# Four narrow self-attentions of an eight-core decoder: value products in 32-column tiles, one zero-padded key tile per head

## The chip, the cores and the metric

The kernel runs on the 8 cores of one Trainium2 chip, one program on each. The batch has four sequences of 512 tokens; two cores share a sequence, compute the same thing up to the last layer, and there take half of the tokens each. Nothing is exchanged between cores. The metric is the time on the device in microseconds (us) of the slowest core, the median of the runs.

## The reference

A decoder of four layers on x (4 x 512 x 128), each layer a self-attention, a cross-attention on 77 context rows, and a feed-forward part. The change touches the four self-attentions whose heads are 8 wide (16 heads): those of layers 0 and 1, and the two of layer 2.

```python
# layer 0: causal; ALiBi adds slope(head) * (key position - query position) to the scores
# layer 1: all keys; scores * alpha(head) + beta(head); gamma(head) and v * (1 + ka) on the value side
attn = softmax(q @ k.T / sqrt(8) ...)          # 16 heads, 512 x 512
# layer 2, twice: "g" keys and values through a 32-wide latent, causal; "l" a window of 32 tokens
def qk_norm(x):
    return x * jax.lax.rsqrt(jnp.mean(x * x, axis=-1, keepdims=True) + EPS)
q, k = (rope(q, BASE), rope(k, BASE))
q, k = (qk_norm(q), qk_norm(k))
k, v = (repeat_kv(k), repeat_kv(v))            # 4 key heads serve 16 query heads
probs = jax.nn.softmax(scores, axis=-1)
```

## The kernel before

The kernel is written with engine queues and semaphores by hand. Each of the 13 parts ("sublayers", list SUBLAYERS) is one block: all engines start it together and meet at its end. Weights of the next sublayer are loaded while one runs.

All attentions are of the class Attention. A sublayer begins with Norm: VectorE (DVE) takes mean and variance, writes the normalized rows xn (L593, L591 where it is the rms kind), TensorE (PE) turns them, and ScalarE (ACT) writes the features xt (L608, or L610 with a gain). GpSimd (POOL) meanwhile runs fill (L856): it clears q_heads (L861, L881) and v (L871) and sets the columns of ones in v.

For the narrow attentions q and k are projected, split in a rounded high and a low part (so that one pass of the rounded type gives nearly full precision), and "spread" (L957, L958, L966) into strips of 32 rows, one per head: three copies of the 8 features and rows for ALiBi, the mask, and the running maximum. q_heads holds a head's strip with zeros in the other 96 rows, so that one product of 128 rows against the keys of four heads picks one head.

For each head there are two passes of score products. First queries by keys (kind "score", L1347, with the mask added by L1350): DVE reduces each to its negated maximum (L1450). When the heads of a unit are done ("guard") the maxima are turned (L1366) and added to the queries (L1464). Then keys by queries (kind "expo", L1393, mask L1396): ACT takes the exponential into p (L1537). The value product (L1412) has 128 columns of v as its weights, all but 16 of them zero: 8 value columns for the head, and 8 ones for its sum, at places that differ by head, so that 8 heads add up in one PSUM bank. v and p are full float32. At the end the sums are lifted (L1515), inverted (L1486) and multiplied on, and the output projection (L1550) runs tile by tile. `plan` writes the order of all these steps out; every engine walks the same list.

The helper keep_warm (L501) issues products on zeros whose result nobody reads. Two lines of the plan put them beside the first units' scores:

```python
for u in range(len(self.units)):
    ...
            ev += [("warm",)] * (u < RAMP and not self.wide)     # RAMP = 2, two products each
```

In both attentions of layer 2 the plan is the same, with rope_tensor, rope_vector and rope_scalar ahead of it: rotation, squares, the mean over a head by a product (L1244), square root, and a reciprocal of 128 x 512 and 32 x 512 on DVE (L1270).

Of the kernel before, what the change touches and what calls it, by code (L numbers as in the profile page):

```python
# [98 lines left out]
def spreading():  # L99
# [4 lines left out]
    for name, copies in (("q_high", (0, 8)), ("q_low", (16,)), ("k_high", (0, 16)), ("k_low", (8,))):  # L104
# [7 lines left out]
    add = {n: np.zeros((2, HEADS, STRIP), np.float32) for n in ("q_alibi", "k_alibi", "q", "k")}  # L112
    add["q_alibi"][0, :, BY_KEY], add["q_alibi"][0, :, BY_KEY + 1] = -high, -low
    add["q_alibi"][1, :, BY_QUERY:BY_QUERY + 2] = 1
    add["k_alibi"][1, :, BY_KEY:BY_KEY + 2] = 1
    add["k_alibi"][0, :, BY_QUERY], add["k_alibi"][0, :, BY_QUERY + 1] = high, low
    add["q"][0, :, MASKED:MASKED + 2] = 1
    add["k"][0, :, BY_QUERY:BY_QUERY + 2] = 1
    for side in ("k_alibi", "k"):
        add[side][0, :, MAX_ROW] = 1  # L120
    for name, a in add.items():
        p.add("add_" + name, rows_by_chunk(a.reshape(2, -1)))
    p.add("one_and_position", rows_by_chunk(np.tile(np.stack([np.ones(N), np.arange(N)]).astype(np.float32), 4)))
    return p

# [82 lines left out]
def constants():  # L208
# [11 lines left out]
    p.add("mask_row", m.reshape(1, -1))  # L220

# [7 lines left out]
def packs(w):  # L229
# [38 lines left out]
    nothing, beta = np.zeros((1, 128), np.float32), row(f["L1_attn_beta"])  # L268
    p.add("beta_high", rows_by_chunk(strips(nothing, PLAIN, {BY_QUERY: beta})))
    p.add("beta_low", rows_by_chunk(strips(nothing, PLAIN, {BY_QUERY + 1: beta})))  # L270
# [32 lines left out]
    for kind, base, key in (("g", 1e6, "L2_attn_g"), ("l", 1e4, "L2_attn_l")):  # L303
# [9 lines left out]
        p.add("wk", wk)  # L313
        p.add("wk_swapped", swap_pairs(wk))
# [84 lines left out]
    "step_v", "alpha_ready", "beta_split", "rope_in", "variance", "deviation", "normed", "turned", "features", "ctx_ready", "filled", "ones_filled",  # L399
    "padded", "pair_projected", "ctx_rotated", "high", "low", "copied", "projected", "taken_v", "taken_s", "latent", "latent_kept", "rotated", "squared", "mean_square", "root",  # L400
# [1906 lines left out]
```

## Time and profile before

| | |
|---|---|
| median of 3 runs | 1203.01 us (1199.91 to 1210.74) |
| profiled execution, slowest core | span 1198.1 us; the other seven 1191.0 to 1196.4 us |
| TensorE matmul busy | 85% of the span |
| VectorE, ScalarE, GpSimd busy | 60%, 43%, 8% |
| the four changed sublayers | 128.2 + 152.8 + 140.0 + 103.8 = 524.8 us |

A span runs from the first to the last instruction of the profiled execution; the time of a run also holds what lies around it. Rows of the profile name the line of the kernel, the engine, the operation, what is written and read, and the shape. PE is TensorE's matmul, PEld its weight load. Matmuls overlap in the rows, since each is shown from its start to the end that the profile models: their ends, or the starts of a repeating pattern, tell the pace.

### The profile page before, as it was taken

The page shows a single profiled execution, that of the slowest core. Times are in us where ns is not written, and L with a number is a line of the kernel's source. Part 1 is how long each engine was busy: PE and PEld are TensorE (multiplying, and loading weights), DVE is VectorE, ACT ScalarE, POOL GpSimd, SP SyncE. Part 2 cuts the span into 40 slices and gives each one's busy share as a digit, 9 for nine tenths or more (in the row PEclk, how much of TensorE's full clock was granted, in tenths as well). Part 3 has the DMA queues.
Part 4 walks back from the last instruction along what each step waited for, and adds up shares of the span by engine and source line. Part 5 has one row for each costly group of instructions (what it writes and reads, how often), then busy time and mean ns, then how long its engine had stood idle before and what let it go on. Part 6 is the DMA issues. An engine that isn't in the chain of part 4 may idle for free. (4 is left out here: it accounts for less than half of the span.)

```text
span 1198.1 us, 13505 instructions; the slowest of 8 cores (1191.0 to 1198.1 us)
## 1 busy us (share of the span) xinstructions
PE 1023.8 (85%) x4651; PEld 621.6 (52%) x4651; DVE 713.5 (60%) x1445; ACT 510.4 (43%) x1008; POOL 91.0 (8%) x84
## 2 busy tenths in 40 slices
PE   1799978959999889989994899958978998889888
PEld 0466533634555345545652366526934555578557
DVE  3555478485663456677636666476556755587454
ACT  1234434314344547675431234312354653685342
POOL 3200030040000100000004000040000001000300
PEclk9899979786999999999997899978999998999899
DMA  3000010010000000000000000000000002000300
GB/s 108 1 1 1 1 74 27 1 70 1 1 1 1 21 0 1 1 1 1 1 28 27 1 1 1 24 23 1 1 8 0 1 1 101 1 2 1 149 1 5
DMA packets 3356, 20.61 MB, mean 17 GB/s; under 512 B 653, under 2 KB 1114, under 8 KB 2522
## 3 DMA queue, kind: packets, MB, share of 16 engines
q1 hardware_dynamic: 3290, 19.75, 4.7%
q8 instruction: 39, 0.64, 0.2%
q14 instruction: 27, 0.22, 0.1%
HBM read 19.62 MB, written 0.13 MB: 16 GB/s over the span
## 5 line engine op out<-in xcount | busy, mean ns | idle before, releaser
L1412 PE MATMUL ps<-p,v 128*128 128x512 f32 (+6 forms) x944 | 362.8, 480 | 3.3 <-DVE p L1476 3.3
L1537 ACT ACTIVATE p<-ps 128x512 f32<-128x512 f32 (+6 forms) x392 | 197.9, 508 | 332.3 <-PE ps L1396 157.3
L501 PE MATMUL ps<-idle,identity_b 128*128 128x512 bf16 x603 | 177.7, 412 | 13.2 <-PEq L1614 9.2
L1412 PEld LDWEIGHTS ps<-p,v 128*128 128x128 f32 x944 | 160.9, 194 | 38.1 <-DVE p L1476 9.7
L1450 DVE TENSOR_REDUCE guard_thin<-ps 128x1 f32<-128x512 f32 (+4 forms) x256 | 122.2, 495 | 90.9 <-PE ps L1350 63.4
L1393 PE MATMUL ps<-q_heads,k_parts 128*128 128x512 f32 (+4 forms) x288 | 152.1, 542 | 7.5 <-DVE q_heads L1464 6.5
L1486 DVE RECIPROCAL sums<-sums 128x128 f32<-128x128 f32 x86 | 81.5, 947 | 71.2 <-ACT sums L1515 70.5
L1388 PE MATMUL ps<-q_high,k_both 128*128 128x512 f32 (+4 forms) x184 | 109.0, 593 | 2.3 <-DVE q_low L1459 2.2
L1347 PE MATMUL ps<-k_parts,q_heads 128*128 128x512 f32 (+4 forms) x256 | 105.0, 425 | 0.7 <-DVE guard_thin L1450 0.3
L1450 DVE TENSOR_REDUCE guard_wide<-ps 128x1 f32<-128x512 f32 (+1 forms) x128 | 82.2, 655 | 18.3 <-PE ps L1347 12.5
L501 PEld LDWEIGHTS ps<-idle,identity_b 128*128 128x128 bf16 x603 | 54.3, 105 | 69.8 <-issue 42.7
L1393 PEld LDWEIGHTS ps<-q_heads,k_parts 128*128 128x128 f32 x288 | 55.6, 193 | 42.7 <-issue 17.4
L1347 PE MATMUL ps<-k_both,q_high 128*128 128x512 f32 (+1 forms) x128 | 65.7, 516 | 8.6 <-DVE guard_wide L1450 2.9
L619 PE MATMUL ps<-consts,xn 128*128 128x128 f32 x48 | 13.8, 383 | 62.7 <-DVE xn L593 49.9
L1347 PEld LDWEIGHTS ps<-k_parts,q_heads 128*128 128x128 f32 x256 | 52.1, 204 | 26.0 <-issue 19.5
L1390 PE MATMUL ps<-q_low,k_high 65*128 65x512 f32 (+4 forms) x184 | 65.6, 357 | 0.0
L1464 DVE TENSOR_TENSOR q_heads<-q_heads,ps 32x512 fp32r<-32x512 f32 (+1 forms) x80 | 50.4, 630 | 21.9 <-PE ps L1366 21.0
L861 POOL MEMSET q_heads<- 128x2048 f32 x6 | 10.8, 1804 | 676.4 <-POOLq L1614 338.8
L1213 DVE TENSOR_TENSOR k_both<-ps,k_both 64x512 fp32r<-64x512 f32 (+1 forms) x56 | 32.2, 574 | 31.5 <-ACT k_both L1180 30.6
L1388 PEld LDWEIGHTS ps<-q_high,k_both 128*128 128x128 f32 x184 | 35.8, 195 | 26.5 <-issue 19.7
L1390 PEld LDWEIGHTS ps<-q_low,k_high 65*128 65x128 f32 x184 | 35.6, 193 | 23.1 <-issue 23.1
L1020 DVE CAST q_heads<-ps 32x512 fp32r<-32x512 f32 (+1 forms) x48 | 30.5, 636 | 23.7 <-PE ps L966 23.3
(321 smaller groups left out, 1510.6 us busy)
## 6 DMA issues: line engine op xcount, KB each, us to landing
v<-in_L_ffn_gate_up SPq DMA_DIRECT2D x1, 2816.0 KB, 14.5
weights_odd<-in_L_ffn SPq DMA_DIRECT2D x1, 2135.0 KB, 8.7
weights_odd<-in_L_attn SPq DMA_DIRECT2D x1, 2113.0 KB, 8.4
weights_odd<-in_L_xattn SPq DMA_DIRECT2D x1, 2050.0 KB, 8.0
weights_odd<-in_L_ffn SPq DMA_DIRECT2D x1, 1540.0 KB, 8.2
weights_odd<-in_L_xattn SPq DMA_DIRECT2D x1, 1359.0 KB, 5.8
weights_even<-in_L_xattn SPq DMA_DIRECT2D x1, 832.5 KB, 4.3
weights_odd<-in_L_attn_g SPq DMA_DIRECT2D x1, 816.5 KB, 4.2
```

What stands on the lines that cost most here:

```text
L501: e.matmul(self.ps[:, bank, :], self.identity_b[:, :], self.idle[:, :], start=True, stop=True, skip_group_check=True)
L1020: last = copy(co.q_heads[r, qc:qc + self.nq], bank[r, 0:self.nq])
L1213: e.tensor_tensor(low, self.pair_source(kind)[rows, 0:n], high, ALU.subtract).then_inc(s["low"], 1)
L1347: last = e.matmul(bank[:, at:at + m], q[r, qc + qt * 128:qc + qt * 128 + 128], k[r, kc:kc + m], start=True, stop=mask is None, skip_group_ ...
L1388: e.matmul(bank, co.k_both[:, kc:kc + 128], co.q_high[:, qc:qc + m], start=True, stop=False, skip_group_check=True)
L1390: last = e.matmul(bank, co.k_high[0:65, kc:kc + 128], co.q_low[0:65, qc:qc + m], start=False, stop=mask is None, skip_group_check=True)
L1393: last = e.matmul(bank, co.k_parts[:, kc:kc + 128], co.q_heads[:, qc:qc + m], start=True, stop=mask is None, skip_group_check=True)
L1412: last = e.matmul(ps[:, VALUE_BANK + g % 2, first:first + m], co.v[0:keys, self.v_cols(pos, t)], co.p[0:keys, n % 4, place], start=opens a ...
L1450: last = e.tensor_reduce(g[:, qt:qt + 1], bank[:, i * LOCAL:i * LOCAL + m], AX.X, ALU.max, negate=True)
L1464: last = e.tensor_tensor(q, q.bitcast(F32), ps[r, TURN_BANK, 0:self.nq], ALU.add)
L1486: link(e.reciprocal(sums, sums))
L1537: e.activation(co.p[0:keys, n % 4, 0:m], bank, ACT.Exp, scale=self.scale).then_inc(s["probs"], 1)
```

## The change

The four sublayers leave Attention and become narrow_sublayer with the new class Narrow.

- Value products (L2203 of the new kernel): the weights are 32 columns of v_narrow (8 values, and ones), for one head; four heads write the four quarters of PSUM's partitions, each at its own column tile of the array. v and p stay float32.
- Keys: the spread writes the four heads of a chunk into one tile of 128 rows, and each head gets its own padded copy k_pads, which is that tile times a column of zeros and ones. In layers 0 and 1 DVE and ACT write two each for the first four heads, ACT all twelve of the rest, from PSUM (L2232). In layer 2 there are only four, written by DVE. Queries of four heads are one tile, q_units.
- Layer 2 is "bounded": no score pass, no maximum and no guard; the exponential is taken of the scores as they are. The norms of rope are found by rows: 80 values per row of tokens, squared, reduced and inverted, then spread out and turned (L2021, L2026).
- GpSimd clears nothing in these sublayers; v_narrow and guard_narrow are set once, in the first block. In layer 2 it copies the keys' roots (L2099).
- The maximum is reduced over two PSUM banks at a time; the value banks are lifted once per four heads, turned, inverted by 16 values per row (L2305), scaled, and turned back before the output projection.
- Fillers: 3 products before the first score, 1 after each score of the first unit, 4 at the end, none later.
- The two narrow cross-attentions stay in Attention. The one of layer 3 now also clears guard_thin in its fill.
- Constants: "spreading" is smaller, "quadrants" (128 x 1536) is new, one more load and one more cast at the start. Semaphores are shared among kinds of sublayers.

```diff
@@ class Narrow (new), the parts the prediction speaks of
+    def unit_steps(self, u):
+        unit = self.units[u]
+        if self.pattern == "full":
+            return [((h, kt, 0, 0),) for kt in range(NT) for h in unit]
+        if self.pattern == "causal" and not self.bounded:
+            return ([((h, 0, 0, 0),) for h in unit] + [((h, 1, 0, 0), (h, 3, 0, 384)) for h in unit]
+                    + [((h, 2, 0, 0),) for h in unit])
...
+            elif kind == "value":
+                r = x[1]
+                c, kt = self.rounds[r]
+                e.wait_ge(s["probs"], self.round_after[r] + 1)
...
+                for j in range(4):
+                    h = 4 * c + j
+                    n, at = self.place[(h, kt)]
+                    last = e.matmul(ps[32 * j:32 * j + 32, self.value_banks[c % 2], first:first + wide],
+                                    self.value_tile(h, kt), self.probs(n)[:, at:at + wide], start=r % NT == 0,
+                                    stop=r % NT == NT - 1, skip_group_check=True, tile_position=(0, 32 * j))
+                last.then_inc(s["valued"], 1)
...
+    def attend_scalar(self, e):
+        ...
+                if side == "q":
+                    e.activation(self.q_unit(self.chunk_units(c)[0]), ps[:, MISC_BANK, :], ACT.Copy)\
+                        .then_inc(s["q_kept_s"], 1)
+                else:
+                    if c == 3:
+                        e.wait_ge(s["expo"], self.first_expo[self.chunk_units(1)[0]])
+                    for h in range(4 * c, 4 * c + 4):
+                        e.activation(self.pad(h), ps[:, MISC_BANK, :], ACT.Copy,
+                                     scale=co.c("quad_columns")[:, 2 + h % 4:3 + h % 4]).then_inc(s["pads_s"], 1)
...
+    def gpsimd(self, e):
+        if self.rope:
+            e.wait_ge(s["q_roots_spread"], 1)
+            for t in range(NT):
+                ...
@@ fill
         if not self.wide:
+            if not self.relu:
+                e.memset(co.guard_thin[:, :, :, :], 0.0)
             e.memset(co.q_heads[:, 0:4 * N].bitcast(F32), 0.0).then_inc(s["padded"], 1)
@@ SUBLAYERS
-    ("L0_attn", 0, dict(wide=False, pattern="causal", scale=8 ** -0.5, alibi=True, norm={})),
+    ("L0_attn", 0, dict(narrow=True, pattern="causal", scale=8 ** -0.5, alibi=True, norm={})),
...
-    ("L1_attn", 3, dict(wide=False, alpha=True, value_scale=True, norm={})),
+    ("L1_attn", 3, dict(narrow=True, alpha=True, value_scale=True, norm={})),
...
-    ("L2_attn_g", 6, dict(wide=False, pattern="causal", scale=8 ** -0.5, grouped=True, rope=True, latent=True,
+    ("L2_attn_g", 6, dict(narrow=True, pattern="causal", scale=8 ** -0.5, bounded=True, rope=True, latent=True,
                           norm=dict(again=RMS_EPS), keep_h=True)),
-    ("L2_attn_l", 6, dict(wide=False, pattern="local", scale=8 ** -0.5, grouped=True, rope=True,
+    ("L2_attn_l", 6, dict(narrow=True, pattern="local", scale=8 ** -0.5, bounded=True, rope=True,
                           norm=dict(kind="rms"), add_h=True)),
```

How the order moves, at three places. GpSimd's queue, from the end of the first stage to the first cross-attention, before:

```order
14 L1622 UNCONDITIONAL_BRANCH
15 L2245 ISA
16 L861 MEMSET q_heads 128x2048
17 L871 MEMSET v 128x8320
18 L878 MEMSET v 128x8x8 x8
19 L881 MEMSET q_heads 128x2048 x3
20 L1614 UNCONDITIONAL_BRANCH
```

and now (ISA is the clearing of semaphores):

```order
15 L2361 UNCONDITIONAL_BRANCH
16 L3076 ISA
17 L2353 UNCONDITIONAL_BRANCH
18 L2450 UNCONDITIONAL_BRANCH
19 L3076 ISA
20 L923 MEMSET q_heads 128x2048
```

The clears of layer 0's self-attention (rows 16 to 19) are gone; those of the cross-attention (L923) stay. TensorE's queue in the middle of layer 1's self-attention, before (L1393 expo, L1347 score, L1412 value of one head and key tile):

```order
740 L1393 MATMUL ps<-q_heads,k_parts 128x512
741 L1347 MATMUL ps<-k_parts,q_heads 128x512
742 L1412 MATMUL ps<-p,v 128x512
743 L1393 MATMUL ps<-q_heads,k_parts 128x512
744 L1347 MATMUL ps<-k_parts,q_heads 128x512
745 L1412 MATMUL ps<-p,v 128x512
```

and now (L2181 expo, L2149 two scores of a pair, L2160 guard, L2203 the values of four heads for one key tile):

```order
564 L2149 MATMUL ps<-k_pads,q_units 128x512 x2
565 L2203 MATMUL ps<-v,v_narrow 32x512 x4
566 L2181 MATMUL ps<-q_units,k_pads 128x512
567 L2149 MATMUL ps<-k_pads,q_units 128x512 x2
568 L2181 MATMUL ps<-q_units,k_pads 128x512
569 L2160 MATMUL ps<-quads,guard_narrow 128x128 x4
570 L2203 MATMUL ps<-v,v_narrow 32x512 x4
571 L2181 MATMUL ps<-q_units,k_pads 128x512
```

Value products stood one by one between score products of the whole array; now they come in rounds of four, with no other product between them. ScalarE's queue in layer 1's self-attention after its first exponentials, before:

```order
148 L1090 ACTIVATE k_parts<-ps 128x512
149 L1537 ACTIVATE p<-ps 128x512 x6
150 L1090 ACTIVATE q_heads<-ps 32x512 x2
151 L1537 ACTIVATE p<-ps 128x512 x2
152 L1090 ACTIVATE k_parts<-ps 128x512
153 L1537 ACTIVATE p<-ps 128x512 x14
```

and now (L2247 exponential):

```order
99 L2247 ACTIVATE v<-ps 128x512
100 L2226 ACTIVATE q_units<-ps 128x512
101 L2232 ACTIVATE k_pads<-ps,consts 128x512 x4
102 L2247 ACTIVATE v<-ps 128x512 x14
103 L2226 ACTIVATE q_units<-ps 128x512
104 L2232 ACTIVATE k_pads<-ps,consts 128x512 x4
```

Where one or two copies stood between exponentials, five now stand in a row.

## Rows read from the trace of the kernel before

**Rows 1.** Windows, the changed sublayers: stretch, length, busy (count) PE PEld DVE ACT POOL, clock

```profile
21.20:149.40 128.20, 114.91 (x563) 68.63 (x563) 70.08 (x120) 43.10 (x92) 14.79 (x13) 0.97 0.01 4
251.50:404.30 152.80, 135.86 (x512) 73.70 (x513) 88.65 (x152) 58.32 (x103) 14.79 (x13) 0.90 0.04 14
635.70:775.70 140.00, 119.19 (x581) 67.36 (x582) 83.00 (x142) 44.31 (x95) 14.79 (x13) 0.91 0.02 7
775.70:879.50 103.80, 83.24 (x547) 61.62 (x548) 68.72 (x136) 29.25 (x62) 14.79 (x13) 0.88 0.04 14
```

**Rows 2.** Timeline (start, duration), heads of L1_attn, L0_ffn, L2_attn_g, L0_attn, L2_attn_l

```profile
253.63 7.06 POOL L871 MEMSET v<- 128x8320 f32 x1
254.26 12.62 DVE L593 TENSOR_SCALAR xn<-x,mv,small 128x128 f32<-128x128 f32 x4
...
267.60 0.60 ACT L608 ACTIVATE xt<-ps 128x512 f32<-128x512 f32 x1 [13.58 <-PE ps L619]
...
206.83 1.12 DVE L593 TENSOR_SCALAR xn<-x,mv,small 128x128 f32<-128x128 f32 x4
...
208.36 0.60 ACT L608 ACTIVATE xt<-ps 128x512 f32<-128x512 f32 x1 [0.27 <-PE ps L619]
...
638.82 6.06 DVE L580 TENSOR_SCALAR small<-small 128x4 f32<-128x4 f32 x1
645.56 5.99 DVE L586 TENSOR_SCALAR h<-x,mv,small 128x128 f32<-128x128 f32 x4
...
653.15 0.69 ACT L610 ACTIVATE xt<-ps,weights_odd 128x512 f32<-128x512 f32 x1 [8.03 <-PE ps L619]
...
37.24 0.60 ACT L608 ACTIVATE xt<-ps 128x512 f32<-128x512 f32 x1 [12.06 <-PE ps L619]
...
791.74 0.69 ACT L610 ACTIVATE xt<-ps,weights_even 128x512 f32<-128x512 f32 x1 [13.58 <-PE ps L619]
```

**Rows 3.** Line L1393 in each changed sublayer: count, ns, first to last start

```profile
L1393 PE MATMUL ps<-q_heads,k_parts x64: 362/526/692, 57.4 to 139.4; 128*128 128x512 f32 x16, 128*128 128x384 f32 x16, 128*128 128x256 f32 x16, 128*128 128x128 f32 x16
L1393 PE MATMUL ps<-q_heads,k_parts x64: 473/796/988, 291.5 to 392.8; 128*128 128x512 f32 x64
L1393 PE MATMUL ps<-q_heads,k_parts x64: 362/526/692, 686.8 to 766.3; 128*128 128x512 f32 x16, 128*128 128x384 f32 x16, 128*128 128x256 f32 x16, 128*128 128x128 f32 x16
L1393 PE MATMUL ps<-q_heads,k_parts x64: 305/320/425, 821.0 to 869.7; 128*128 128x160 f32 x48, 128*128 128x128 f32 x16
```

**Rows 4.** Timeline, TensorE, L1_attn, one repeat of its pattern

```profile
331.98 1.02 PE L1412 MATMUL ps<-p,v 128*128 128x512 f32 x2
332.44 0.79 PE L1393 MATMUL ps<-q_heads,k_parts 128*128 128x512 f32 x1
333.07 0.39 PE L1347 MATMUL ps<-k_parts,q_heads 128*128 128x512 f32 x1
333.30 1.02 PE L1412 MATMUL ps<-p,v 128*128 128x512 f32 x2
```

**Rows 5.** Timeline, TensorE, L0_attn, a score and its mask

```profile
92.34 0.47 PE L1347 MATMUL ps<-k_parts,q_heads 128*128 128x512 f32 x1
92.66 0.23 PE L1350 MATMUL ps<-causal_b,identity_b 128*128 128x128 bf16 x1
```

**Rows 6.** Timeline, TensorE, L2_attn_l, products of 160 columns

```profile
851.25 0.32 PE L1393 MATMUL ps<-q_heads,k_parts 128*128 128x160 f32 x1
...
851.45 0.32 PE L1393 MATMUL ps<-q_heads,k_parts 128*128 128x160 f32 x1
```

**Rows 7.** Groups by line in L1_attn: busy, mean ns, idle before

```profile
L1450 DVE TENSOR_REDUCE guard_thin<-ps 128x1 f32<-128x512 f32 x64 | 43.8, 691 | 26.0 <-PE ps L1347 25.7
L1537 ACT ACTIVATE p<-ps 128x512 f32<-128x512 f32 x64 | 38.1, 597 | 61.1 <-PE ps L1393 61.1
```

**Rows 8.** Timeline, TensorE, start of L1_attn, eight fillers

```profile
251.53 1.89 PE L501 MATMUL ps<-idle,identity_b 128*128 128x512 bf16 x8 [1.88 <-PEq L2072]
```

**Rows 9.** Line L893: a product with 32 columns of weights

```profile
L893 PE MATMUL ps<-xt,weights_odd x2: 1057/1058/1059, 653.9 to 654.7; 128*32 128x512 f32 x2
```

More of the change, by code:

```diff
@@ L127, in by_head, with quadrant_columns @@
+    p.add("identity_r", np.eye(128, dtype=np.float32))
+    return p
+def quadrant_columns():
+    q, head = np.arange(128) // 32, np.arange(128) % 32 // 8
+    a, b = (q == 1).astype(np.float32), np.where(q == 1, -1, q != 3).astype(np.float32)
+    return np.stack([a, b] + [(head == j).astype(np.float32) for j in range(4)], 1)
 def by_head(w, order):
@@ L468, in __init__ @@
         self.consts_made = ctx.enter_context(nc.semaphore("consts_made"))
-        self.loop_sems = ([s for half in self.sets for s in half.values()]
-                          + list(self.loaded.values()) + [self.x_loaded])
     @contextmanager
@@ L958, in project @@
             e.matmul(bank, co.spread(f"spread_{side}_low")[r, :], low[r, 0:self.nq], start=False, stop=False)
-            if self.alpha and side == "q":
-                e.wait_ge(s["beta_split"], 2)
-                one = co.spread("one_and_position")[32 * c:32 * c + 1, :]
-                for part in range(2):
-                    e.matmul(bank, co.beta_parts[32 * c:32 * c + 1, part * 128:part * 128 + 128], one,
-                             start=False, stop=False)
             r = slice(32 * c, 32 * c + 2)
-            last = e.matmul(bank, co.spread("add_" + side + ("_alibi" if self.alibi else ""))[r, :],
-                            co.spread("one_and_position")[r, 0:self.nq], start=False, stop=True)
+            last = e.matmul(bank, co.spread("add_" + side)[r, :],
+                            co.quad("line_one_and_position")[r, 0:self.nq], start=False, stop=True)
         elif kind == "kc":
@@ new lines, in narrow_sublayer, with _ @@
+def narrow_sublayer(core, load_next, clear, key, number, norm, narrow, keep_h=False, add_h=False, **kinds):
+    sub = Sublayer(core, key, number)
+    s, w = sub.s, sub.w
+    at = Narrow(sub, **kinds)
+    nm = Norm(sub, next_table=None if at.rope or at.value_scale else ACT.Exp, gain=w("g") if "g" in sub.at else None,
+              keep=core.h if keep_h else None, source=core.h if add_h else core.x, **norm)
+    into = core.h if keep_h or add_h else core.x
+    with core.nc.Block() as block:
+        @block.sync
+        def _(sp):
+            load_next(sp)
+            if at.value_scale:
+                ka_sync(sub, sp)
+        @block.gpsimd
+        def _(pool):
+            clear(pool)
+            at.gpsimd(pool)
+        @block.vector
+        def _(dve):
+            link = chained(dve, s["step_v"])
+            dve.wait_ge(core.loaded[key], 16)
+            nm.vector(dve, link)
+            at.project_vector(dve, link)
+            at.attend_vector(dve, link)
+            at.output_vector(dve, link, into)
+            if add_h:
+                flat = lambda a: a[:, :, :].rearrange("p i d -> p (i d)")
+                dve.tensor_tensor(flat(core.x), flat(core.x), flat(core.h), ALU.add).then_inc(s["added"], 1)
+        @block.scalar
+        def _(act):
+            act.wait_ge(core.loaded[key], 16)
+            nm.scalar(act)
+            at.project_scalar(act)
+            at.attend_scalar(act)
+            core.load_table(act, ACT.Sqrt, 2 * number + 1)
+        @block.tensor
+        def _(pe):
+            pe.wait_ge(core.loaded[key], 16)
+            nm.tensor(pe)
+            at.project_tensor(pe)
+            at.attend_tensor(pe)
+            at.output_tensor(pe)
@@ L2242, in clear @@
             def clear(pool):
-                nums = [x.num for x in core.sets[(number + 1) % 2].values()]
+                nums = core.set_nums[(number + 1) % 2]
                 assert nums == list(range(nums[0], nums[-1] + 1))
```

715 lines of the change are left out of this document (680 added, 35 removed).

## The prediction

> **What bounds the kernel now.** I first cut the span at the starts of the sublayers and asked for busy times by stretch. The four changed sublayers take 524.8 of the 1198.1 us, with TensorE busy for 80 to 90% of each and VectorE for 55 to 66% [rows 1]. Everything else stays as it is, apart from two small things named below. Then I read each of the four in three pieces: the head (from its start to the features xt), the preparation (from xt to the first expo product, L1393), and the rest (the loop over heads and the output).
>
> In the head VectorE ends last: four scalings of 128 columns take 12.62 us in L1_attn and 1.12 us in L0_ffn [rows 2]. What differs is GpSimd, which is clearing v for 7.06 us at the time, and then the rest of q_heads. In the rest TensorE ends last. Its pattern in L1_attn repeats after 1.32 us (331.98 to 333.30), and the ends in those rows split it into 0.23 for the expo, 0.23 for the score and 0.86 for the value product [rows 4]. A value product is two instructions of the full array in float32, and it alone is 64 x 0.86 = 55 us there.
>
> **Part by part.** *Head.* With no clears on GpSimd the scalings should take what they do in L0_ffn. xt starts 16.1 us into L1_attn, 16.0 into L0_attn and L2_attn_l, and 3.6 into L0_ffn [rows 1, 2]: 12.5 + 12.4 + 12.1 us (the rms kind has two small steps more). In L2_attn_g L580 falls from 6.06 to about 0.2 and L586 from 5.99 to about 1.1, so 10.8. Sum 48 us. Next after that is TensorE's projection, which hangs on xt alone. Bounds 40 and 52.
>
> *Preparation.* Now 20.2 (L0_attn), 23.9 (L1_attn), 33.7 and 29.3 us [rows 2, 3]. Layers 0 and 1: one spread more (three slow products, 1.3 us), but the first guard waits for four paired reductions instead of eight with two fillers after each. I take 18.7 and 21, a gain of 4. Layer 2: no scores, no guard, and no reciprocals of 512 columns. The new chain: float32 products at the lower clock, of which L893 shows 0.8 us for each of two instructions at 512 columns [rows 9]: rows of q 1.7, rows of k 0.5, both q products 3.3, both k products 1.7 to 3.3, so 7.2 to 8.8. Then VectorE, at about 0.65 for 512 columns (691 ns is the nearest row [rows 7]): rotation of k, two scalings by the roots, low part, merging, four padded keys, 11 steps, 7.2; and 0.6 for ScalarE's rounding between. That makes 15.8, and 17.5 with the latent step: gains of 13.5 and 16.2. GpSimd's copies of the roots (L2099) come while VectorE rotates; their price isn't in the trace. The head shows how much it can cost when both work, so up to 5 us each. Sum 34 us, bounds 20 and 42.
>
> *Value products.* All four together: 64 products of 512 columns in L1_attn (55.0 us), 1280 columns per head in L0_attn and L2_attn_g (2.5 x 0.86 x 16 = 34.4 each), 608 in L2_attn_l (16.3). Sum 140 us. That 32 columns of weights make a product no shorter by itself is seen in L893 [rows 9]. So everything depends on how far four of them overlap, which no row shows. Bounds: no overlap, gain 0; four abreast, gain 105. Each head's product is two instructions, and both go to the same column tile. If TensorE starts them in the order of the queue, the second instruction of head j has to follow the first, and only it can run beside the first of head j+1. A round is then five slots instead of eight: gain 3/8, 52.5 us. I take this.
>
> The Trainium skill, page "TensorE: Matmul & The Clock Gate", section "Part 3: Packing small matmuls — row/col tiling", says that matmuls start and end strictly in program order; by it the five slots hold, and no row here shows it.
>
> *Changing between whole array and tiles.* 64 rounds. A product of 160 columns lasts 0.32 from start to end, while it adds 0.12 to the pace (0.20 with its mask of 0.08 [rows 5, 6]); the 0.20 between is what a pipeline that has to run empty could cost, twice per round. Bounds 0 and 26; I take 0.25 per round, a loss of 16.
>
> The Trainium skill, page "TensorEngine Tiling (Array Packing)", section "Key Properties", says that a change of the tiling mode drains TensorE; without it this term would be 0.
>
> *Fillers.* In the loop 32 fillers stood in three sublayers and 16 in the fourth (RAMP): 112 x 1.89/8 [rows 8], 26 us. They lay on TensorE's path, since it ended last.
>
> *Scores of layer 2.* 14 heads fall inside the loop. L2_attn_g: 2.5 x 0.23 + 4 masks x 0.08 = 0.9 per head [rows 4, 5], 12.5; L2_attn_l: 4 x 0.20 [rows 6], 11.2; guards' turns and the keys' spreads, some 8. Sum 32. What is late next is TensorE again (expo and values), with ScalarE at about half its time.
>
> *Padded keys on ScalarE.* In layers 0 and 1 five copies of 512 columns (about 0.6 each, as L1537 [rows 7]) stand in one block, three times; before, three copies were spread out. Behind them are exponentials, and behind those the expo product after next on TensorE, whose queue waits in order. A block of 3 us is about twice a step of the loop. I take 1 us per block: a loss of 6 over both sublayers. Bounds 0 and 14.
>
> *Output.* Reciprocals of 16 values in place of 128, but two turns more: gain 4, bounds 0 and 8. *Elsewhere:* one more load and cast at the start, and a clear of guard_thin ahead of q_heads in L3_xattn, on which VectorE's scalings may wait: a loss of 2.
>
> The sum: 48 + 34 + 52.5 - 16 + 26 + 32 - 6 + 4 - 2 = 172.5. Of the profiled execution 1198.1 - 172.5 = 1025.6 is left. The median lies 4.9 above that span, which would give 1030. A count from the other side (each new loop as the sum of its products, without the idle that the loops carry now) comes out some 10 to 15 us lower. I forecast **1025 us**.
>
> **Rivals.** *Four abreast.* If both instructions of all four heads overlap, values take a quarter: another 52.5 us, minus what then ends last. In L1_attn ScalarE has 38.1 + 9 + 2.4 and VectorE 28 double reductions of 1.22 (twice 512 columns at the rate of L1450 [rows 7]) plus guards, about 50 us each, beside TensorE's 52: some 7 us are lost to that. About 978. The Trainium skill's same Part 3 gives a 2.38-fold gain for three column tiles; this is the case in which that holds for float32 pairs too. Against it: nothing lets one pair's second instruction be overtaken.
>
> *No overlap at all.* Then the values keep their 140 us: 1025 + 52.5, 1078. For it: L893 is as slow as a wide product [rows 9], so a narrow one uses the engine for as long.
>
> *Slower than before.* Tiled products could neither overlap nor be pipelined: each of the 512 instructions would show the 0.20 of its run-through, and as much again for weights that can't come in beside a running product. 1078 + 512 x 0.40 = 1283. The point from which it decides: more than 0.24 us per instruction. Against it: in the pattern of L1_attn [rows 4] products follow each other without any such gap.
>
> *The change doesn't do what it says:* the heads stay long because something else than the clears held VectorE. 1025 + 48 = 1073. Against it: L0_ffn has the same instructions at a tenth of the time.
>
> **How the numbers follow.** Five slots 0.50 (its own range 1000 to 1050, from the preparation's and ScalarE's bounds); four abreast 0.18; no overlap 0.20; heads stay long 0.04; slower 0.02; 0.06 for several stalls together, between 1050 and 1110. The range reaches from 955 to 1088 and so takes in the three large cases with most of their spread. The measurement can tell about 1% from no change. Faster by over 1% is everything but the last cases: 0.97; within 1% 0.01; slower 0.02.
>
> **What would show it.** Head: scalings of 1.1 us and xt at 3.6 us. Values: within a round the pace of the L2203 instructions; 0.43 x 5 = 2.2 us for a round of 512 columns, 0.9 if four abreast, 3.4 if none. Layer 2: first expo 16 to 18 us behind xt. ScalarE: after five copies a gap on TensorE of about 1 us. I would be wrong by most if the rounds' pace is another, or if TensorE, with fewer fillers, falls to the lower of its two clocks (1.2 instead of 2.4 GHz) inside the loops, where the four sublayers have 0.88 to 0.97 of full clock now [rows 1].

## The result, and the profile after

The changed kernel takes **1011.44 us** (median of 4 runs, 1008.63 to 1022.58), where the kernel before took 1206.88 in the same session (4 runs, 1199.91 to 1231.06): **0.841 of it, 95% interval 0.833 to 0.848**. Forecast were 1025, range 955 to 1088. The profiled execution took 1008.84 us; its slowest core has a span of 1007.1, the others 987.7 to 1005.0. In some executions of any kernel part of the cores are a few per cent slower, at a lower clock; in two profiled executions below (one tile, and fillers around the first guards) only the other cores are read, and the ratios of the first four experiments come out up to 2% too low, as all runs of the kernel before on that chip were slow in this way (1225.83 us at best). Against [rows 1] that span is 191.0 shorter, 183.1 of it in the four sublayers and 7.9 outside them. First those four whole, as windows of the trace after (stretch, length, busy with count of PE, PEld, DVE, ACT, POOL, then granted clock):

```profile
21.36:124.46 103.10, 91.76 (x520) 54.68 (x521) 40.42 (x76) 43.72 (x83) 0.00 (x0) 0.86 0.02 5
223.13:337.58 114.45, 97.81 (x464) 48.22 (x465) 57.62 (x107) 61.51 (x110) 0.00 (x0) 0.86 0.05 19
565.92:628.73 62.81, 58.26 (x379) 33.71 (x380) 20.72 (x61) 31.41 (x42) 0.99 (x4) 0.92 0.05 16
628.73:690.07 61.34, 55.98 (x369) 40.61 (x370) 19.56 (x55) 20.70 (x33) 1.00 (x4) 0.72 0.07 24
```

L0_attn went from 128.2 to 103.1 us, L1_attn from 152.8 to 114.5, L2_attn_g from 140.0 to 62.8, L2_attn_l from 103.8 to 61.3. The clock is lower than in [rows 1] in three of the four, in L2_attn_l by 0.16.

*Head and preparation.* The timeline of L1_attn (start, duration) answers to [rows 2], and line L2181, the expo products of each sublayer, to [rows 3]:

```profile
225.17 1.11 DVE L653 TENSOR_SCALAR xn<-x,mv,small 128x128 f32<-128x128 f32 x4
226.70 0.60 ACT L668 ACTIVATE xt<-ps 128x512 f32<-128x512 f32 x1 [1.78 <-PE ps L679]
```

```profile
L2181 PE MATMUL ps<-q_units,k_pads x64: 305/418/796, 45.3 to 114.2; 128*128 128x512 f32 x16, 128*128 128x384 f32 x16, 128*128 128x128 f32 x16, 128*128 128x256 f32 x16
L2181 PE MATMUL ps<-q_units,k_pads x64: 388/496/796, 244.7 to 327.2; 128*128 128x512 f32 x64
L2181 PE MATMUL ps<-q_units,k_pads x64: 305/422/796, 587.2 to 620.7; 128*128 128x512 f32 x16, 128*128 128x384 f32 x16, 128*128 128x128 f32 x16, 128*128 128x256 f32 x16
L2181 PE MATMUL ps<-q_units,k_pads x64: 307/482/502, 646.5 to 682.4; 128*128 128x160 f32 x48, 128*128 128x128 f32 x16
```

xt stands at 3.6 us in L1_attn, and at 4.0, 5.8 and 3.7 in the other three: 48.4 us less than before in sum. From xt to the first expo it takes 19.9, 18.0, 15.4 and 14.1 us, 39.7 less in sum.

*From the first expo product to the end of each sublayer,* windows of the kernel before and then of the changed one. This pair of tables is the one on which most of what follows rests:

```profile
57.40:149.40 92.00, 90.57 (x483) 56.74 (x483) 47.21 (x89) 36.98 (x79) 0.00 (x0) 1.00 0.00 1
291.40:404.30 112.90, 111.58 (x370) 61.35 (x371) 58.79 (x90) 47.21 (x80) 0.00 (x0) 0.97 0.00 1
686.80:775.70 88.90, 86.76 (x467) 53.93 (x468) 47.08 (x90) 35.19 (x76) 0.00 (x0) 1.00 0.00 1
821.00:879.50 58.50, 56.26 (x451) 49.58 (x452) 35.60 (x91) 20.88 (x45) 0.00 (x0) 1.00 0.00 1
```

```profile
45.23:124.46 79.23, 70.00 (x446) 42.79 (x447) 30.47 (x52) 37.59 (x73) 0.00 (x0) 0.89 0.00 1
244.69:337.58 92.89, 80.09 (x341) 38.38 (x342) 42.31 (x58) 51.32 (x92) 0.00 (x0) 0.85 0.00 1
587.18:628.73 41.55, 40.17 (x294) 24.03 (x295) 6.08 (x21) 24.62 (x30) 0.00 (x0) 0.88 0.01 1
646.52:690.07 43.55, 41.27 (x294) 31.87 (x295) 6.78 (x22) 14.73 (x23) 0.00 (x0) 0.61 0.00 1
```

352.3 us became 257.2, 95.1 less; the terms of my sum for this piece (52.5 - 16 + 26 + 32 - 6 + 4) make 92.5. But the loops before ran at the full clock with TensorE idle for 7.1 us of 352; the loops after have it idle for 25.7, and granted clocks of 0.89, 0.85, 0.88 and 0.61. Since the clock has two levels, 1.2 and 2.4 GHz, twice what is missing from 1 is the share of time at the lower one: 17, 28, 10 and 34 us, 89 in all, against 7 before.

*The value rounds.* TensorE in L1_attn, timeline (start, duration from first start to last end), where [rows 4] had one value product every 0.86:

```profile
297.25 1.06 PE L2203 MATMUL ps<-v,v_narrow 128*32 128x512 f32 x8
298.25 0.50 PE L2181 MATMUL ps<-q_units,k_pads 128*128 128x512 f32 x1
298.58 0.62 PE L2149 MATMUL ps<-k_pads,q_units 128*128 128x512 f32 x2
```

Eight instructions of 512 columns, two for each of four heads, are through in 1.06 us, and the next product starts 1.00 behind the first. Of the single records four start within 0.02 us of each other and the other four 0.45 us later. That is the 0.9 of "four abreast", not the 2.2 of five slots.

*Layer 2's loop.* TensorE in L2_attn_l; the same product and mask as in [rows 6]:

```profile
646.52 0.47 PE L2181 MATMUL ps<-q_units,k_pads 128*128 128x160 f32 x1 [1.03 <-issue]
646.79 0.36 PE L2185 MATMUL ps<-local_t_b,identity_b 128*128 128x160 bf16 x1
646.88 0.48 PE L2181 MATMUL ps<-q_units,k_pads 128*128 128x160 f32 x1
647.17 0.36 PE L2185 MATMUL ps<-local_t_b,identity_b 128*128 128x160 bf16 x1
647.26 0.48 PE L2181 MATMUL ps<-q_units,k_pads 128*128 128x160 f32 x1
...
669.54 0.79 PE L1853 MATMUL ps<-q_high,quads 32*128 32x512 f32 x1 [0.67 <-DVE o L2307]
```

A pair takes 0.37 us, where it takes 0.20 at the full clock. TensorE had waited 1.03 us for the four padded keys just before (and 0.82 us for VectorE, three microseconds earlier). From 646 us to 680 the granted clock is 0.50, although TensorE pauses only once in that time, for the 0.67 us of the last row.

*Layers 0 and 1.* TensorE's waits in L1_attn (who waits for what: sum, times, longest), and ScalarE's copies of the later padded keys:

```profile
PE ps L2160 <- DVE guard_narrow L2290: 6.6, 6, 1.5
PE ps L1853 <- ACT q_units L2226: 2.1, 3, 0.7
...
PE ps L2181 <- DVE q_units L2296: 1.5, 1, 1.5
PE ps L2181 <- ACT v L2247: 1.5, 3, 0.6
```

```profile
L2232 ACT ACTIVATE k_pads<-ps,consts 128x512 fp32r<-128x512 f32 x12 | 7.3, 690 | 4.7 <-PE ps L1865 4.7
```

The largest is one that I hadn't named: each of six guards comes one expo step behind its last score, and stands until VectorE has reduced that score (1.22 us a pair of banks).

Since the slowest core sets the time, what one core shows isn't enough. The same program gives each core another history of the clock. L2_attn_l, from start to start of its windows, took 51.4, 55.9, 51.4, 61.3, 55.8, 61.3, 51.4 and 55.8 us on cores 0 to 7, at granted clocks of 0.90, 0.82, 0.90, 0.72, 0.82, 0.72, 0.90, 0.82; L0_attn between 98.0 (0.93) and 111.0 (0.78).

### The profile page after: what moved, and what is told of

It reads as the page before. It is cut to its first block and busy times, and to the rows that moved or that the text cites. A ratio compares the mean times of both kernels' runs of the same rounds, so it can differ in the third digit from the quotient of the medians.

```text
span 1007.1 us, 11838 instructions; the slowest of 8 cores (987.7 to 1007.1 us)
## 1 busy us (share of the span) xinstructions
PE 866.7 (86%) x4183; PEld 523.9 (52%) x4183; DVE 540.1 (54%) x1198; ACT 493.0 (49%) x924; POOL 36.7 (4%) x42
## 5 line engine op out<-in xcount | busy, mean ns | idle before, releaser
L1468 PE MATMUL ps<-p,v 128*128 128x512 f32 (+5 forms) x432 | 175.9, 504 | 4.9 <-DVE p L1532 4.9
L1593 ACT ACTIVATE p<-ps 128x512 f32<-128x512 f32 (+3 forms) x168 | 90.5, 543 | 122.7 <-PE ps L1446 94.1
L2247 ACT ACTIVATE v<-ps 128x512 f32<-128x512 f32 (+3 forms) x144 | 91.1, 655 | 100.2 <-PE ps L2185 75.2
L556 PE MATMUL ps<-idle,identity_b 128*128 128x512 bf16 x363 | 106.4, 418 | 9.8 <-PEq L2442 4.2
L2181 PE MATMUL ps<-q_units,k_pads 128*128 128x512 f32 (+4 forms) x256 | 99.9, 454 | 6.8 <-DVE q_units L2296 2.3
L2290 DVE TENSOR_REDUCE guard_narrow<-ps 128x2 fp32r<-128x1024 f32 (+2 forms) x64 | 64.5, 1023 | 54.1 <-PE ps L2152 28.9
L1468 PEld LDWEIGHTS ps<-p,v 128*128 128x128 f32 (+1 forms) x432 | 76.1, 193 | 26.7 <-DVE p L1532 11.2
L2181 PEld LDWEIGHTS ps<-q_units,k_pads 128*128 128x128 f32 x256 | 61.7, 243 | 43.2 <-issue 23.5
L556 PEld LDWEIGHTS ps<-idle,identity_b 128*128 128x128 bf16 x363 | 34.4, 105 | 50.3 <-issue 31.6
L2149 PE MATMUL ps<-k_pads,q_units 128*128 128x512 f32 (+3 forms) x128 | 50.8, 471 | 0.9 <-DVE guard_narrow L2290 0.9
L2203 PE MATMUL ps<-v,v_narrow 128*32 128x512 f32 (+4 forms) x512 | 50.1, 502 | 1.4 <-ACT v L2247 1.4
L2305 DVE RECIPROCAL small<-ps 128x4 f32<-128x4 f32 (+1 forms) x28 | 5.8, 209 | 67.5 <-PE ps L2212 67.5
```

The costliest lines, as they stand in the source:

```text
L556: e.matmul(self.ps[:, bank, :], self.identity_b[:, :], self.idle[:, :], start=True, stop=True, skip_group_check=True)
L1468: last = e.matmul(ps[:, VALUE_BANK + g % 2, first:first + m], co.v[0:keys, self.v_cols(pos, t)], co.p[0:keys, n % 4, place], start=opens a ...
L1593: e.activation(co.p[0:keys, n % 4, 0:m], bank, ACT.Exp, scale=self.scale).then_inc(s["probs"], 1)
L2181: last = e.matmul(out, self.pad(h)[:, kt * 128:kt * 128 + 128], self.q_unit(u)[:, first:first + wide], start=True, stop=mask is None, skip ...
L2247: e.activation(out, src, ACT.Exp, scale=self.scale).then_inc(s["probs"], 1)
L2290: e.tensor_reduce(out, ps[:, 2 * (n % 2):2 * (n % 2) + 2, 0:wide], AX.X, ALU.max, negate=True)\
```

## Experiments

Twelve runs of edited or repeated kernels. A ratio is always against the kernel before on the same chip; stages are compared in the traces.

**Overlap of the value products: whole array.** The weights of four heads side by side, 128 columns, no tile:

```diff
-    last = e.matmul(ps[32 * j:32 * j + 32, bank, first:first + wide], self.value_tile(h, kt), probs,
-                    start=r % NT == 0, ..., tile_position=(0, 32 * j))
+    last = e.matmul(ps[:, bank, first:first + wide], self.value_tiles(c, kt), probs,
+                    start=r % NT == 0 and j == 0, ...)
```

> The changed kernel (1011 us) with its value products on the whole array again: weights of 128 columns (those of four heads) and no column tile, everything else untouched. The output is not the reference's, since each head's sum then takes in the other three. A round of 512 columns takes 1.06 us in the changed kernel; eight instructions of 0.43 would take 3.4. Four abreast: 163 head products of 512 columns at 0.86 instead of a quarter of that, some +105 us, less 5 to 20 for a TensorE that is busier and so keeps its clock: 1090 to 1115 us. Five slots of eight (my forecast): +52, 1063 us. No overlap, the gain came from somewhere else: 1011 us, within 10.

1117.96 us (6 runs, 1096.48 to 1146.40), 0.898 of before (0.886 to 0.910); the profiled execution took 1096.48 with a span of 1094.7, 87.6 above the changed kernel's. The four sublayers of its slowest core:

```profile
20.38:149.76 129.38, 118.42 (x520) 74.54 (x521) 40.62 (x76) 43.55 (x83) 0.00 (x0) 0.86 0.01 4
255.25:403.35 148.10, 132.09 (x465) 70.63 (x466) 57.65 (x108) 61.23 (x110) 0.00 (x0) 0.90 0.04 15
632.37:715.96 83.59, 78.63 (x379) 48.94 (x380) 20.74 (x61) 31.58 (x42) 0.99 (x4) 1.00 0.03 12
715.96:779.54 63.58, 58.23 (x369) 48.27 (x370) 19.56 (x55) 21.00 (x33) 1.00 (x4) 0.89 0.06 23
```

Together 424.7 instead of 341.7: 83.0 us. With cores of a similar clock set against each other it is more: L0_attn 26.3 (0.86 in both), L1_attn 33.7 (0.90 and 0.86), L2_attn_g 24.5 (against the 59.1 of the cores that have 1.00), L2_attn_l 12.2 (against the 51.4 of those that have 0.90), 96.7 in sum. Five slots would have given 52. So the four heads' products overlap in full. The 96.7 are what is left of that after the cost of changing to tiles and back, which this kernel never pays.

**The same in one tile.**

```diff
-    ... ps[32 * j:32 * j + 32, bank, first:first + wide], ... tile_position=(0, 32 * j))
+    ... ps[0:32, bank, first:first + wide], ... tile_position=(0, 0))
```

> The changed kernel with its value products of 32 columns all in the first column tile, none beside another; the output is not the reference's, since the four heads' sums fall together. If the gain is the overlap of different tiles, this costs as much as the whole array does, 1090 to 1115 us, with rounds of 3.4 us at 512 columns. If a product of 32 columns is shorter by itself, or instructions of one tile overlap too, it stays below 1050. What it differs from the run on the whole array by is the price of changing between tiles and whole array, 64 times forth and back: 16 us by my forecast, 0 if the change is free.

1139.89 us (4 runs). A round in core 0, L1_attn:

```profile
350.49 0.40 PE L2181 MATMUL ps<-q_units,k_pads 128*128 128x512 f32 x1
350.82 3.62 PE L2203 MATMUL ps<-v,v_narrow 128*32 128x512 f32 x8
354.37 0.50 PE L2181 MATMUL ps<-q_units,k_pads 128*128 128x512 f32 x1
```

The same three products on the whole array, core 0 of the run before this one:

```profile
349.64 0.39 PE L2185 MATMUL ps<-q_units,k_pads 128*128 128x512 f32 x1
349.87 3.59 PE L2207 MATMUL ps<-v,v_narrow 128*128 128x512 f32 x8
352.90 0.79 PE L2185 MATMUL ps<-q_units,k_pads 128*128 128x512 f32 x1
```

And L1_attn in one tile as a window:

```profile
256.50:409.84 153.34, 136.08 (x464) 58.62 (x465) 57.57 (x107) 61.38 (x110) 0.00 (x0) 0.91 0.04 14
```

3.55 us to the next product instead of 1.00: a product with 32 columns of weights is no shorter by itself, and instructions of one tile follow each other at 0.43. Eight of those are 3.43; 0.12 more pass until the whole array goes on. From the end of the product ahead to the end of the one behind, a round takes 3.98 in one tile and 3.66 on the whole array, 0.32 more. L1_attn took 5.2 us more at a clock of 0.91 than on the whole array at 0.90: 0.33 for each of 16 rounds, for the change forth and back. In L0_attn it is 131.5 against 129.4, both at 0.86, 0.13 a round. My 0.25 lies between; the ends of the rows speak for 0.3 where a round has 512 columns.

The queue holds four value products in a round, head by head, and the trace shows two records for each. If both records of a head had to start before the next head's first, the second of the first head, which can't start before 0.43 in its tile, would hold up the other heads. The round would take 2.2 us; it takes 1.06. The Trainium skill, page "TensorE: Matmul & The Clock Gate", section "Part 2: What happens when you issue a matmul", says that matmuls stay in program order. This case's trace fits that if the four products are what keeps its order (four records start within 0.02 us, the other four 0.45 later); it contradicts it for the eight records taken head by head, as I had taken them. Which record belongs to which head it doesn't show.

**The clears.**

```diff
             clear(pool)
+            for n in range(2):
+                pool.memset(core.v[:, 0:8320], 0.0).then_inc(s["relu"], 1)
+                pool.wait_ge(s["relu"], n + 1)
             at.gpsimd(pool)
```

> The changed kernel with two clears of 8320 columns of v put back on GpSimd at the start of each of the four sublayers (14 us in each, ScalarE's first exponential waits for them, which is due later anyway). If GpSimd's clears held VectorE in the heads: the four scalings take some 12.6 us instead of about 1.1, xt at 16 us instead of 4, together 40 to 50 us, so 1050 to 1060 us. If the heads became shorter for another reason: within 5 us of 1011.

In this run ScalarE's first exponential waits for both clears as well. 1068.21 us (4 runs), 0.867 of before (0.856 to 0.879), more than the 1050 to 1060 expected. Its spans average 1053.4 us over the eight cores, where the changed kernel's average 998.7. The head of L1_attn on its slowest core, timeline:

```profile
234.69 14.12 POOL L2367 MEMSET v<- 128x8320 f32 x2 [92.80 <-POOLq L2905]
...
235.30 0.38 DVE L626 BATCH_NORM_AGGREGATE mv<-stats 128x2 f32<-128x6 f32 x4
235.71 6.03 DVE L633 TENSOR_SCALAR small<-mv 128x4 f32<-128x4 f32 x1
...
242.29 7.17 DVE L653 TENSOR_SCALAR xn<-x,mv,small 128x128 f32<-128x128 f32 x4
...
250.09 0.60 ACT L668 ACTIVATE xt<-ps 128x512 f32<-128x512 f32 x1 [8.05 <-PE ps L679]
```

xt is 15.7 us behind the start again instead of 3.6. And the rows show how: a TENSOR_SCALAR on four values takes 6.03 us instead of 0.17 and ends where GpSimd's first clear does (241.74, half of 14.12 behind 234.69); the first two of the four scalings, at 248.9, end right behind the second clear (248.8), and the other two take 0.33 each. The statistics (L626, 0.38 us) and a reciprocal between the two (0.18 us) run on beside the clears unhindered. The Trainium skill, page "SBUF — State Buffer", section "SBUF: two separate sides", calls the port pair that VectorE and GpSimd share "an exclusive lock, not a bandwidth split"; the trace agrees, with waits that end with the clear.

**More fillers ahead of layer 2's loops.**

```diff
         self.spread_tensor(e, "q", 0, 0)
-        co.keep_warm(e, WARM_FIRST, MISC_BANK)      # 3
+        co.keep_warm(e, 8, MISC_BANK)
```

> The changed kernel with five more products that nobody reads ahead of the first expo product of the two sublayers of layer 2 (8 instead of 3, 0.27 us each at full clock), where TensorE waits 1.0 to 1.1 us for the padded keys and falls to the lower clock right behind. If the lower clock is what holds layer 2: L2_attn_l loses the 34 us at half clock and falls from 61 to some 45 to 50 us, L2_attn_g from 63 to some 58; 15 to 20 us together, 991 to 996 us. If the loops are held by something else, or if the clock falls anyway: within 3 us of 1011.

1008.71 us (4 runs), 0.821 of before (0.815 to 0.827). The two sublayers of layer 2 on its slowest core, and the first pairs of L2_attn_l's loop:

```profile
564.53:623.61 59.08, 54.75 (x382) 31.74 (x386) 20.74 (x62) 31.26 (x42) 1.00 (x4) 1.00 0.05 17
623.61:670.99 47.38, 42.53 (x372) 30.43 (x375) 19.56 (x56) 20.36 (x33) 1.00 (x4) 1.00 0.09 31
```

```profile
639.77 1.67 PE L556 MATMUL ps<-idle,identity_b 128*128 128x512 bf16 x7
641.39 0.31 PE L2181 MATMUL ps<-q_units,k_pads 128*128 128x160 f32 x1
641.55 0.24 PE L2185 MATMUL ps<-local_t_b,identity_b 128*128 128x160 bf16 x1
641.59 0.32 PE L2181 MATMUL ps<-q_units,k_pads 128*128 128x160 f32 x1
```

61.3 became 47.4 and 62.8 became 59.1, 17.6 us in the slowest core, and all eight cores have the same 59.1 and 47.4 now. Five products that fill an idle microsecond keep the whole loop at the full clock. The time of the kernel fell far less than that, to 1008.71 where 991 to 996 were expected: two cores had 131.4 us in L2_xattn (clock 0.81), which takes 116.4 in the others (0.99), and they ended last.

**Earlier scores, later guards.**

```diff
-SCORE_LEAD, GUARD_LAG, ROUND_LAG, ENDING_LAG, SPREAD_LEAD = 3, 1, 2, 2, 4
+SCORE_LEAD, GUARD_LAG, ROUND_LAG, ENDING_LAG, SPREAD_LEAD = 6, 3, 2, 2, 4
```

> The changed kernel with its scores six expo steps ahead instead of three, and each guard three steps behind its last score instead of one. TensorE waits 6.6 us in L1_attn and 4.8 in L0_attn, in six places each, for the last reductions ahead of a guard, and 1.5 and 0.8 for the first corrected query rows. If these waits are on the path: 6 to 12 us less in the two sublayers together, since only the first guard, ahead of which nothing else can run, keeps its wait. If ScalarE's exponentials set the pace of these loops, the waits only move to the expo products: within 3 us of the unedited kernel.

1007.96 us (4 runs), 0.839 of before (0.833 to 0.845). The unedited kernel beside it on the same chip:

> The changed kernel once more, unedited, for the other runs of this chip to be set against. All theories: 0.82 to 0.85 of the kernel before.

It took 1015.78 (5 runs), 0.8415 (0.833 to 0.851). L1_attn of the edited kernel's slowest core, and TensorE's waits for guards there:

```profile
233.88:347.63 113.75, 100.58 (x464) 51.32 (x465) 57.86 (x108) 60.55 (x110) 0.00 (x0) 0.82 0.05 19
```

```profile
PE ps L2181 <- ACT v L2247: 2.8, 5, 0.9
...
PE ps L2160 <- DVE guard_narrow L2290: 1.4, 1, 1.4
```

The waits for guards went (6.6 to 1.4), but others took 1.8 of those 5.2 us (idle time fell from 16.6 to 13.2), and the time stayed: 111.7 to 113.7 us over the cores, 112.4 to 114.4 before. The clock is lower at the same time, 0.82 to 0.87 against 0.86 to 0.88. In L0_attn the cores average 106.3 us against 103.0. By themselves, the waits aren't worth their length. Whether the clock is what took their place isn't shown by this run alone.

**Fillers around the first guard of L0_attn and L1_attn.**

```diff
+                if guarded == 0:
+                    ev.append(("fill", 7))
                 ev.append(("guard", guarded))
+                if guarded == 0:
+                    ev.append(("fill", 6))
```

> The changed kernel with 7 products that nobody reads ahead of the first guard of L0_attn and L1_attn and 6 behind it, where TensorE waits 1.5 us twice in L1_attn and then runs at half clock for 14 us. If that stretch at half clock lies on the path: 5 to 10 us less in the two sublayers together. If the loop is held by VectorE and ScalarE there, or if the clock falls all the same: within 3 us of the unedited kernel, or 1 to 2 us more for fillers that end behind the wait.

1016.92 us (4 runs, 1004.74 to 1057.65), 0.838 of before (0.828 to 0.849): not to be told from the unedited kernel by its time. In cores 0 to 3 L1_attn takes 110.3 to 112.2 us, some 2 less; L0_attn takes 96.8 to 105.3 there, as wide a spread as before.

**Padded keys shared.** Two of four later padded keys by VectorE, behind ScalarE's two, in L0_attn and L1_attn:

```diff
+            elif kind == "spread" and x[1] == "k":
+                e.wait_ge(s["pads_s"], 2 * c + 2)
+                for h in range(4 * c, 4 * c + 4, 2):
+                    e.tensor_scalar(self.pad(h), ...).then_inc(s["pads_v"], 1)
```

> The changed kernel with two of the later heads' four padded keys written by VectorE, behind ScalarE's two, in L0_attn and L1_attn (12 copies fewer on ScalarE at 0.69 us, 12 more on VectorE at 0.48). My forecast priced ScalarE's block of five copies at 1 us each time, 6 in all. If the block is on the path: 3 to 6 us less. If it is covered: within 2 us, or up to 4 us more, because VectorE's reductions, for which the guards wait, now stand behind the pads.

1015.70 us (4 runs), 0.845 (0.840 to 0.850): no change. L1_attn has 114.7 to 115.3 us, 1 more, and L0_attn 106.4 on the average of the cores against 103.0. ScalarE's block isn't worth taking apart in this way; what it costs where it stands isn't shown by it, as VectorE's copies now delay the reductions.

**Half exponentials in L1_attn.**

```diff
+                if self.pattern == "full":
+                    src, out = src[:, 0:256], out[:, 0:256]
                 e.activation(out, src, ACT.Exp, scale=self.scale).then_inc(s["probs"], 1)
```

> The changed kernel whose exponentials in L1_attn read and write 256 of 512 columns (some 0.35 instead of 0.62 us); the other half isn't computed, so the output isn't the reference's. L1_attn takes 112.0 to 114.5 us unedited. If ScalarE and the two expo banks set the pace of its loop (four exponentials and a pause of 0.83 us behind each value round, as between 305 and 310 us of the trace): 64 exponentials shorter by 0.27, 10 to 17 us less. If TensorE alone sets it, by its products and its clock: within 2 us.

One run, which computes half of the probabilities of L1_attn. The 64 exponentials take 384 ns each instead of 598, 13.7 us less on ScalarE. L1_attn takes 110.0 us on six cores, 110.5 on the other two, 2 to 4 less. So ScalarE isn't what sets the pace either; a fifth to a third of what it saved arrives.

**All that helped.** Both sets of fillers, and in layer 2 each expo product of the first unit waits for its own head's padded key instead of all four:

```diff
+                if self.rope and u == 0:
+                    e.wait_ge(s["pads_v"], max(h for h, _, _, _ in self.expos[n]) + 1)
```

> The changed kernel with three edits that are to make it faster: eight instead of three products that nobody reads ahead of the first expo product in layer 2, 7 and 6 such products around the first guard in layers 0 and 1, and in layer 2 each expo product of the first unit waiting only for its own head's padded key instead of all four. From the stage times of the single edits: L2_attn_l 61 to 47 and L2_attn_g 63 to 59 on the slowest core, 1 us more in each by the shorter wait, 1 to 3 us in each of layers 0 and 1. Set against the unedited kernel of this call: 1.5 to 2.5% less (15 to 25 us). If other stages of other cores take the slowest core's place (they differ by 10 us and more, with the clock): under 1% less.

1003.70 us (8 runs, 997.45 to 1022.10), 0.829 of before (0.824 to 0.835). The unedited kernel beside it:

> The changed kernel once more, unedited, for the other runs of this chip to be set against: 0.83 to 0.85 of the kernel before.

It took 1015.41 (6 runs), 0.841 (0.835 to 0.847). That is 1.2% less by the medians, where 1.5 to 2.5% were expected. Layer 2 is at 58.9 and 47.2 us; but L0_attn was at 97.9 to 110.9 over the cores, with clocks of 0.93 to 0.79.

**Fillers ahead of the later guards too.**

```diff
-    e.wait_ge(s["maximum"], ...)
     self.misc_wait(e, x)
+    if u:
+        co.keep_warm(e, 5, MISC_BANK)
+    e.wait_ge(s["maximum"], ...)
```

> The kernel with the three edits (fillers ahead of layer 2 and around the first guards, the shorter wait), and five more products that nobody reads ahead of each later guard of L0_attn and L1_attn, in the bank that the guard will use, where TensorE waits 0.8 to 1.1 us for VectorE's last reduction. In the kernel with earlier scores the same waits went and the clock fell instead (0.87 to 0.83 in L1_attn), so that the time stayed. If waits cost time here mainly through the clock: granted clock of L1_attn up from 0.90 to 0.95 or more, L0_attn from 0.79 to 0.93 to 0.93 or more on all cores, 2 to 5 us less in L1_attn and 3 to 10 on the slow cores in L0_attn, 0.81 to 0.825 of the kernel before. If the clock falls through other waits too (for ScalarE's copies between the spreads): within 1% of 0.829, and 5 x 0.2 us more in each sublayer for fillers that end behind the waits.

998.57 us (8 runs, 989.83 to 1035.59) on another chip, 0.830 of before (0.824 to 0.835), so no better than the last one by its ratio. The profiled execution took 992.22, and its slowest core has in L0_attn and L1_attn:

```profile
20.03:120.75 100.72, 94.83 (x559) 56.38 (x559) 40.53 (x77) 43.44 (x83) 0.00 (x0) 0.91 0.02 5
226.11:338.18 112.07, 103.69 (x502) 50.57 (x503) 57.66 (x107) 61.46 (x110) 0.00 (x0) 0.88 0.06 19
```

L0_attn is now at 99.5 to 102.6 us on all eight cores instead of 97.9 to 110.9, at 0.88 to 0.92. L1_attn didn't rise to 0.95 as the theory wanted (0.88 to 0.93; 109.5 to 112.1 us): three waits of 0.7 us for ScalarE's copy between two spreads are still in it.

## Why the prediction came out as it did

The time lies 14 us below the forecast and inside the range, and the three pieces of the sum were near: 48.4 for the head (48), 39.7 for the preparation (34), 95.1 for the rest (92.5). The third isn't a success. Two steps in it were wrong, and that they cancelled is luck.

**Values: the failed step.** "If TensorE starts them in the order of the queue, the second instruction of head j has to follow the first ... A round is then five slots instead of eight: gain 3/8, 52.5 us. I take this." The round takes 1.06 us, two slots. The rival "four abreast" named the mechanism and its price, 105; measured with the change of tiling it is 97, where I had 52.5 - 16 = 36.5. I gave that rival a chance of 0.18, on the argument that "nothing lets one pair's second instruction be overtaken", which no row had shown.

**The lower clock and the waits: a step that the sum lacks.** I named the clock as a risk and put no number to it, and I treated the removed fillers (26 us) as pure gain. The loops after carry 89 us at the lower clock against 7, and 18.6 us more of idle TensorE. In layer 2, 44 of those 89 cost 17.6 us, which is measured; the other cores agree, with 55.9 - 47.4 = 8.5 us for some 20 at the lower clock. At the same 0.4 a microsecond the other 45 of layers 0 and 1 would cost 18; that is an estimate. With the idle time it makes some 50 to 55 us.

The account then comes to 98 to 103 us: 97 for the values with their tiling, 56 for fillers, scores, pads and output as forecast, less 50 to 55. 95.1 were seen. Of its parts the 97 and the 17.6 are measured by an edit; the 18 are an estimate, and the edits in layers 0 and 1 gave back only 2 to 3 us in each, on the average of the cores. What of the 56 belongs to which term wasn't tried one by one, and the sum left out the fillers behind the last expo product: L501 has 71 in the four sublayers before, L556 has 16 now.

*Elsewhere: wrong in sign.* I had 2 us more outside the four sublayers; the slowest core has 7.9 less. Of the 18.5 us by which its span undercuts my 1025.6, these 9.9 are the largest part (0.4 come from the head, 5.7 from the preparation, 2.6 from the loops). L0_xattn has 2.6 less, L3_xattn 2.2, L1_ffn 1.7, L1_xattn 1.4. On the average of the eight cores it is only 2.5 less, so most of it comes from which core ended last in the one trace and in the other. What brought it wasn't tried.

*Head: right,* in size and in mechanism; the clears alone bring back 12 us in each head, and the changed kernel's spans 54.7 us on average. The surplus over 48 I put down to the clock behind the heads (L2_attn_g and L2_attn_l vary there as well), but haven't shown it.

*Preparation: 5.7 us better than forecast.* L2_attn_g and L2_attn_l took 15.4 and 14.1 where I had 17.5 and 15.8; layers 0 and 1 took 19.9 and 18.0, where I had 18.7 and 21. Two prices of layer 2 were too high. The four padded keys cost 0.48 us each on VectorE instead of my 0.65, which is 0.7 us in each. And I had priced the projections at the lower clock, where the granted clock was 1.00 (634 to 640 us): both q products of L2_attn_l, the row below, took 1.96 us instead of 3.3.

```profile
635.01 1.96 PE L2010 MATMUL ps<-xt,weights_even 128*128 128x512 f32 x4
```

*Changing between array and tiles: right in size,* 0.13 to 0.33 a round against 0.25. *ScalarE's pads:* each is 0.69 us long, but four in a row are through in 2.42, so their pace is the 0.6 of the forecast; that the blocks cost 6 us is neither shown nor excluded. *TensorE as what ends last:* right in layer 2, whose loops have it idle for 1.4 and 2.3 us. In L1_attn nothing alone ends last: taking the guards' waits away, and cutting ScalarE's work by 13.7 us, each moved it by 0.6 to 4 us.

Of "what would show it", the line on rounds (2.2, 0.9 or 3.4 us) did its work at first sight. The line on the clock was the other one that mattered, and it was only a warning.

## What to carry to other kernels

Products with 32 columns of weights, put in four column tiles, run four abreast in float32 too, where each is a pair of instructions: 1.0 us instead of 3.4 for four products of 512 columns. When such a change thins out TensorE's work, look at each wait ahead of a loop: one idle microsecond went ahead of 34 us at half clock on the slowest core here, and five products that nobody reads, in the very place of the wait, kept the loop at the full clock on all eight, at no cost in L2_attn_l (47.4 us, as on the best cores without them). Removed fillers belong in the sum twice, once as gained time and once as clock, and both on the core where it comes out worst, as the slowest core is the result. Keep GpSimd's clears away from VectorE's scalings; they don't share, one waits for the other's end.

## What the hardware showed unexpectedly

- The same L2_attn_l takes 47.4, 51.4, 55.9 or 61.3 us on different cores of one execution of the unedited kernel (the first repetition) at clocks of 1.00, 0.90, 0.82 and 0.72, and always one of these four in the three profiled executions of that kernel. With the pause ahead of its loop filled, all cores are at 47.4.
- At half clock a busy loop needn't come back soon: from 646.5 to 668.9 us, and again from 669.5 on, TensorE had no gap, and its clock rose only at 680.
- A wait that is taken away may come back as clock. In L1_attn 5 us of waits for guards went, 1.8 of them into other waits, six of the eight cores are at a clock of 0.82 or 0.83 where they had 0.86 to 0.88, and the time moved by 0.6 us on average.
- A TENSOR_SCALAR of four values waits 6 us for a running clear on GpSimd, while the statistics of VectorE run on.
